# Routed lists in 32 tiles of 256 rows and 7 of 128, rings of six, and the product with low rows last in the shared FFN's chunks

## The chip, the cores and the metric

The kernel runs on one core of one Trainium2 chip. The metric is the device time of one execution in microseconds. Busy times, waits and starts come from one profiled execution, whose times count from its first instruction.

## What is computed

A cross-attention block and a feed-forward block with one expert per token, on 64 sequences of 128 tokens (8,192 tokens, width 128):

```python
x = x + xattn(ctx, ctx, layernorm(x), Wk, Wv, bv, Wq, bq, Wo, bo)     # softmax over 77 keys
h = layernorm(x)
shared = gelu(h @ w1s) * (h @ w2s) @ w3s                                # 128 -> 512 -> 128
idx = argmax(h @ Wg, axis=-1)                                           # one of 8 experts
final = sum over e of where(idx == e, gelu(h @ W1[e]) * (h @ W2[e]) @ W3[e], 0)
x = x + shared + final
```

## The kernel before

**First stage.** The 64 sequences go through in 16 groups of four: attention, residual, second normalisation, choice of the expert, and the shared FFN. For every token, POOL scatters the normalised row into its expert's list in memory (`to_lists`, L516). The shared FFN of a group is cut into four chunks of 128 inner columns (`up`, L1173 to L1175; 64 chunks in all, numbered n; group s = n // 4). The products keep more than one part of float32: weights and rows are split into a high and a low part, and a product is hi x hi, hi x low rows and low weights x hi, three matmuls of 512 columns into one bank, for the gate and for the second factor. ACT writes the high rows (`evac_hi`, L628), DVE subtracts and writes the low ones (`low`, L826). ACT computes gelu (L610), DVE multiplies (`inner`, L836), PE does the down product (`down`, L1184). Order on each engine is the order in which the code is written; semaphores join the engines.

**Between the stages** DVE builds two tables from the lists' lengths by a chain of small operations, each waiting for the one before (`link`): `te`, the expert of each tile, and `to`, the row at which the tile starts. Chunks 53 to 59 of the shared FFN are written in between. ACT and SP pad the end of each list by a DMA (L291). SP loads the first tiles when all list scatters have landed.

**Routed stage.** The lists are worked off in tiles of 256 rows (pairs) or 128 rows (singles): 30 pairs and 11 singles before. A slot of the software pipeline works on three tiles (`slot`, run by `run_routed`): PE turns the input of tile t+2 (`fetch_T`, L1297), makes the up products of t+1 (`r_up`, L1311 to L1313, 24 matmuls of 256 columns for a pair; `s_up`, L1324 to L1326, six of 512 for a single, whose result is turned by `s_turn`, L1333) and the down products of t (`r_down`, L1344). ACT copies the expert's weights (L685) and computes gelu (L693). DVE splits the input (`parts`, L961 and L963), copies w3 (`copy_w3`, L927, its expert read from the table by a register load), multiplies (L933, for a single `s_inner`, L941), and copies results out (`r_out`, L952). POOL adds the rows to the output by an indirect DMA (L557). Every fourth tile is a single (`PERIOD` 4), and so is the last, tile 40. Inputs and outputs stand in rings of eight slots (`RING` 8): SP reloads a slot when its scatter has landed. `run_routed` writes the first ten slots out, then a loop of eight slots in three turns (slots 10 to 33), then the rest. With the last tile PE begins the four chunks of the last group's shared FFN.

Of the kernel before, what the change touches and what calls it, by code (L numbers as in the profile page):

```python
# [11 lines left out]
ALU = mybir.AluOpType  # L12
# [3 lines left out]
P = 128  # L16
# [7 lines left out]
PAIRS = 30  # L24
# [5 lines left out]
RING = 8  # L30
PERIOD = 4
# [12 lines left out]
SPARE_PAIRS = 2  # L44
SPARES = 2 * SPARE_PAIRS + SINGLES
PADS = E + SPARES
# [42 lines left out]
def xattn_moe(nc, x, ctx_t, keys_in, values_in, w1s, w2s, w3s, W1, W2, W3, out):  # L89
# [4 lines left out]
    with ExitStack() as stack:  # L94
# [45 lines left out]
        left = sb("left", [1, E])  # L140
        left_end = sb("left_end", [1, E])
        left_step = sb("left_step", [1, E])
        iota_t = sb("iota_t", [1, PAIRS])
        te_f = sb("te_f", [1, PAIRS])
        to_f = sb("to_f", [1, PAIRS])
# [48 lines left out]
        tcmp = xn[0][0:1, 0:PAIRS * E].rearrange("p (c e) -> p c e", e=E)  # L194
        tskip = xn[1][0:1, 0:PAIRS * E].rearrange("p (c e) -> p c e", e=E)
        scmp, sskip = tcmp[:, 0:SINGLES, :], tskip[:, 0:SINGLES, :]

        def pair_entries(table):
            return table[:, :].rearrange("p (c s) -> p c s", s=PERIOD)[:, 0:PAIRS // (PERIOD - 1), 0:PERIOD - 1]

# [89 lines left out]
        def pad(queue, e, row):  # L290
            queue.dma_start(rows[bass.ds(row, P), :], pads[:, e, :]).then_inc(T.padded, 16)  # L291
# [19 lines left out]
        def _(sp):  # L311
# [36 lines left out]
            for i in range(NG):  # L348
                if i + 2 < NG:
                    if i >= 1:  # L350
                        load_x(i + 2)
                    load_ctx(i + 2)
                for n in halves(i):
                    if n >= 2:
                        load_half(n)
                if 0 <= i - 4 < IN_LOOP:
                    store_base(i - 4)
                if i == 13:
                    sp.dma_start(w3[:, 0:E * NK * D].rearrange("p (s d) -> p s d", d=D),
                                 W3.rearrange("e (k p) d -> p (e k) d", p=P)).then_inc(T.w3_loaded, 16)  # L360
                if i == 14:
                    sp.wait_ge(T.padding_ready, PAD_STEPS + 1)
                    sp.dma_start(out[TOK:TOK + DUMMIES, :].rearrange("(q p) d -> p q d", p=P), pads[:, :, 0:D]
                                 ).then_inc(T.dummies_zero, 16)
                    sp.dma_start(rows[LIST_ROWS:LIST_ROWS + SPARES * P, :].rearrange("(q p) c -> p q c", p=P),
                                 pads[:, E:PADS, :]).then_inc(T.spares_padded, 16)
# [20 lines left out]
            pairs_first = rows_at(to[0:1, 0:PERIOD - 1], mybir.EngineType.SP, LIST_ROWS + (SPARES - 2) * P)  # L387
# [18 lines left out]
            for r in range(RING):  # L406
                sp.wait_ge(scattered[r], landed(r, TILES // RING) + (16 if r == (TILES - 1) % RING else 0))
# [12 lines left out]
        def _(pool):  # L420
# [55 lines left out]
            const(nc.gpsimd.iota(iota_t[:, :], [[1, PAIRS]], base=0, channel_multiplier=0,  # L476
# [91 lines left out]
        def _(act):  # L568
# [130 lines left out]
            def slot(t, s):  # L699
                if t_has(s, 2) and s != -1:  # L700
                    if s == 1:
# [31 lines left out]
        def _(dve):  # L733
# [234 lines left out]
            def link(ins):  # L968
# [13 lines left out]
            link(nc.vector.tensor_copy(pairs_f[:, :], pair_i[:, :]))  # L982
            inner(NK * (NG - 3) + 3)
# [7 lines left out]
            link(nc.vector.tensor_tensor(tskip, tcmp, spare[:, :].unsqueeze(1).to_broadcast([1, PAIRS, E]), ALU.mult))  # L991
# [76 lines left out]
        def _(pe):  # L1068
# [89 lines left out]
            def up(n, which=(0, 1)):  # L1158
# [5 lines left out]
                if k == 0:  # L1164
                    pe.wait_ge(T.lo_ready, s + 1)
                for w in which:
# [7 lines left out]
                    mm(dst, hi, slo[s % 2], start=False, stop=False)  # L1174
                    mm(dst, lo, shi[s % 2], start=False, stop=True).then_inc(done, 1)  # L1175
# [245 lines left out]
```

## Time and profile before

| what | us |
|---|---|
| three runs: lowest, median, highest | 435.47, 436.91, 439.14 |
| the profiled execution | 435.45 |
| its span (first to last instruction) | 433.3 |
| PE busy | 419.3 (97%), 3173 matmuls |
| DVE busy | 283.4 (65%) |
| ACT busy | 266.1 (61%) |
| POOL busy | 289.7 (67%) |

PE is TensorE, DVE VectorE, ACT ScalarE, POOL GpSimd. "Idle before, releaser" names what ended an engine's idle time. In a timeline a matmul's time reaches to its modelled end, so matmuls overlap, and the distance of their starts tells the pace. PEld are PE's weight loads.

### The profile page before, as it was taken

The page shows a single profiled execution, that of the slowest core. Times are in us where ns is not written, and L with a number is a line of the kernel's source. Part 1 is how long each engine was busy: PE and PEld are TensorE (multiplying, and loading weights), DVE is VectorE, ACT ScalarE, POOL GpSimd, SP SyncE. Part 2 cuts the span into 40 slices and gives each one's busy share as a digit, 9 for nine tenths or more (in the row PEclk, how much of TensorE's full clock was granted, in tenths as well). Part 3 has the DMA queues.
Part 4 walks back from the last instruction along what each step waited for, and adds up shares of the span by engine and source line. Part 5 has one row for each costly group of instructions (what it writes and reads, how often), then busy time and mean ns, then how long its engine had stood idle before and what let it go on. Part 6 is the DMA issues. An engine that isn't in the chain of part 4 may idle for free.

```text
span 433.3 us, 10321 instructions
## 1 busy us (share of the span) xinstructions
PE 419.3 (97%) x3173; PEld 382.3 (88%) x3173; DVE 283.4 (65%) x815; ACT 266.1 (61%) x511; POOL 289.7 (67%) x389
## 2 busy tenths in 40 slices
PE   7897999999999999999889999999999999999997
PEld 6776888888888888888777999999999999999986
DVE  2786667666766676667777666666666666576653
ACT  2566665566566656676544576766666766676741
POOL 5878887689778877878753065655756657556661
PEclk9999999999999999999999999999999999999999
DMA  8311233134312331289623334434333334343233
GB/s 256 84 36 30 76 101 114 31 114 107 112 43 90 93 114 47 85 221 311 137 74 91 102 53 57 57 46 61 45 58 53 55 52 58 43 61 42 26 32 61
DMA packets 52827, 36.07 MB, mean 83 GB/s; under 512 B 4144, under 2 KB 48304, under 8 KB 52784
## 3 DMA queue, kind: packets, MB, share of 16 engines
q1 hardware_dynamic: 39792, 26.04, 22.2%
q0 software_dynamic: 12272, 8.89, 14.5%
q10 hardware_dynamic: 720, 0.62, 0.5%
q8 instruction: 21, 0.34, 0.3%
q14 instruction: 22, 0.18, 0.1%
HBM read 19.16 MB, written 16.36 MB: 82 GB/s over the span
## 4 chain that ended last, share of the span: by engine, by line
PE 88%; DVE 5%; ACT 2%; issue 2%; DMA 1%; ACTq 1%; DVEq 0%
PE bank L1184 12%; PE bank L1344 9%; PE bank L1173 7%; PE bank L1311 7%; PE bank L1313 7%; PE bank L1312 7%; PE xy L1344 6%; PE bank L1175 6%; PE bank L1174 6%; PE xy L1146 3%; PE xy L1116 3%; PE bank L1125 3%; PE bank L1133 2%; PE xy L1098 2%; PE bank L1091 1%
## 5 line engine op out<-in xcount | busy, mean ns | idle before, releaser
L557 POOL DMA_INDIRECT y<-row_buf,res x61 | 94.8, 1554 | 59.7 <-issue 22.3
L685 ACT CAST w_t<-w 128x1024 fp32r x82 | 85.3, 1044 | 9.7 <-issue 6.5
L516 POOL DMA_INDIRECT token_rows<-stage,pos x64 | 64.3, 1004 | 23.5 <-issue 16.8
L693 ACT ACTIVATE sge<-bank 128x512 f32<-128x512 f32 x71 | 42.4, 597 | 50.3 <-PE bank L1313 48.1
L1311 PE MATMUL bank<-xh,w_t 128*128 128x256 f32 x240 | 72.6, 302 | 0.0
L1313 PE MATMUL bank<-xh,w_t 128*128 128x256 f32 x240 | 67.5, 281 | 0.0
L1312 PE MATMUL bank<-xl,w_t 128*128 128x256 f32 x240 | 67.3, 281 | 0.0
L933 DVE TENSOR_TENSOR sg<-sge,bank 128x512 f32<-128x512 f32 x60 | 41.2, 686 | 35.2 <-ACT sge L693 30.7
L610 ACT ACTIVATE sge<-bank 128x512 f32<-128x512 f32 x64 | 38.7, 605 | 40.0 <-PE bank L1175 30.7
L836 DVE TENSOR_TENSOR sg<-sge,bank 128x512 f32<-128x512 f32 x64 | 43.8, 685 | 28.9 <-ACT sge L610 20.4
L1184 PE MATMUL bank<-w,sg 128*128 128x128 f32 x480 | 58.9, 276 | 1.3 <-DVE sg L836 1.3
L1184 PEld LDWEIGHTS bank<-w,sg 128*128 128x128 f32 x480 | 56.8, 192 | 3.0 <-DVE sg L836 2.1
L1173 PE MATMUL bank<-parts_s,w 128*128 128x512 f32 x128 | 57.4, 448 | 1.9 <-DVE sg L836 1.1
L1175 PE MATMUL bank<-parts_s,w 128*128 128x512 f32 x128 | 50.4, 394 | 0.0
L1174 PE MATMUL bank<-parts_s,w 128*128 128x512 f32 x128 | 50.1, 392 | 0.0
L1311 PEld LDWEIGHTS bank<-xh,w_t 128*128 128x128 f32 x240 | 45.3, 189 | 0.8 <-DVE sg L941 0.8
L1312 PEld LDWEIGHTS bank<-xl,w_t 128*128 128x128 f32 x240 | 45.6, 190 | 0.0
L1313 PEld LDWEIGHTS bank<-xh,w_t 128*128 128x128 f32 x240 | 45.2, 188 | 0.0
L1344 PE MATMUL bank<-res,sg 128*128 128x128 f32 x328 | 43.4, 275 | 0.1
L1344 PEld LDWEIGHTS bank<-res,sg 128*128 128x128 f32 x328 | 40.7, 191 | 1.6 <-DVE sg L946 0.5
L1173 PEld LDWEIGHTS bank<-parts_s,w 128*128 128x128 f32 x128 | 24.0, 188 | 12.9 <-DVE sg L836 6.6
L927 DVE COPY res<-w 128x512 f32 x41 | 18.0, 440 | 22.8 <-issue 17.1
(186 smaller groups left out, 863.8 us busy)
## 6 DMA issues: line engine op xcount, KB each, us to landing
res<-x SPq DMA_DIRECT2D x16, 256.0 KB, 3.9
raw<-L_ffn_W SPq DMA_DIRECT2D x16, 256.0 KB, 3.5
y<-res SPq DMA_DIRECT2D x16, 256.0 KB, 3.3
res<-token_rows SPq DMA_DIRECT2D x30, 129.0 KB, 2.3
cxT<-ctx_t SPq DMA_DIRECT2D x16, 154.0 KB, 2.2
y<-padding SPq DMA_DIRECT2D x1, 1472.0 KB, 9.6
token_rows<-stage,pos POOLq DMA_INDIRECT x64, 2.4
y<-row_buf,res POOLq DMA_INDIRECT x61, 3.3
```

Source lines behind the costliest of these rows:

```text
L516: nc.gpsimd.indirect_dma_start(rows, bass.IndirectOffsetOnAxis(ap=pos[g % 4][:, j:j + 1], axis=0), stage[g % STAGES][:, j * ROW:(j + 1) * ...
L557: nc.gpsimd.indirect_dma_start(out, bass.IndirectOffsetOnAxis(ap=row_in[t.slot][:, j, D:ROW].bitcast(I32), axis=0), row_out[t.slot][:, j * ...
L685: nc.scalar.copy(w12_t[t.slot % 2][:, w * 2 * F:(w + 1) * 2 * F], w12[:, bass.ds(e * (4 * F) + w * 2 * F, 2 * F)].bitcast(F32)).then_inc(T ...
L836: nc.vector.tensor_tensor(into[:, k * 512:(k + 1) * 512], sge[n % 2][:, :], shared_banks(n)[1][:, :], ALU.mult).then_inc(T.inner_ready, 1)
L1173: mm(dst, hi, shi[s % 2], start=True, stop=False)
L1174: mm(dst, hi, slo[s % 2], start=False, stop=False)
L1175: mm(dst, lo, shi[s % 2], start=False, stop=True).then_inc(done, 1)
L1184: last = mm(bank[1][:, j * D:(j + 1) * D], sg[g % 2][:, k * 512 + j * P:k * 512 + (j + 1) * P], w3[:, (E * NK + k) * D:(E * NK + k + 1) * ...
L1311: mm(dst, hi, xh[q][:, :], start=True, stop=False)
L1312: mm(dst, hi, xl[q][:, :], start=False, stop=False)
L1313: last = mm(dst, lo, xh[q][:, :], start=False, stop=True)
L1344: last = mm(bank[5 + j][:, 0:D], gg[t.slot % 2][:, k * wide + j * P:k * wide + (j + 1) * P], w3_t[t.slot % 2][:, k * D:(k + 1) * D], start ...
```

## The change

- Routed lists: 32 pairs and 7 singles, every sixth tile a single and the last (tile 38) as well; rings of six for inputs and outputs. The unrolled head is then slots 0 to 7, and the loop has six slots in four turns (8 to 31).
- The tables have room for 35 pairs (280 comparisons and not 240). When the lists would leave too many odd halves, the last expert gets one pair more; its list is therefore padded by 256 rows. The counts for this are six small operations on DVE, two of which stood later before, and one is added further on.
- SP loads tiles 3 and 4 by the pair table and waits for the single table ahead of tile 5; it stores the base of group 14 after six loads.
- `up`: the first chunk of a group waits for the high rows, makes hi x hi and low weights x hi, and waits for the low rows ahead of the third matmul.
- `s_turn` of the last tile waits for the output copies of the tile before it, as the others do.

```diff
-PAIRS = 30
+PAIRS = 32
 SINGLES = (TOK + E * (P - 1)) // P - 2 * PAIRS
 TILES = PAIRS + SINGLES
...
-RING = 8
-PERIOD = 4
+RING = 6
+PERIOD = 6
+FIRST_LOADS = 3
...
-SPARE_PAIRS = 2
+SPARE_PAIRS = 3
 SPARES = 2 * SPARE_PAIRS + SINGLES
-PADS = E + SPARES
+FIRST_SPARE = E + 1
+PADS = FIRST_SPARE + SPARES
+PAIR_ENTRIES = (PERIOD - 1) * SINGLES
...
         def pad(queue, e, row):
-            queue.dma_start(rows[bass.ds(row, P), :], pads[:, e, :]).then_inc(T.padded, 16)
+            if e == E - 1:
+                queue.dma_start(rows[bass.ds(row, 2 * P), :].rearrange("(j p) c -> p j c", j=2), pads[:, e:e + 2, :]
+                                ).then_inc(T.padded, 16)
+            else:
+                queue.dma_start(rows[bass.ds(row, P), :], pads[:, e, :]).then_inc(T.padded, 16)
...
-            for k in range(PERIOD - 1):
+            for k in range(FIRST_LOADS):
                 load_tile(tile(0, k), pairs_first[k])
             store_base(NG - 3)
-            sp.wait_ge(T.single_tables, 1)
-            for k in range(PERIOD - 1, RING):
+            for k in range(FIRST_LOADS, RING):
+                if k == PERIOD - 1:
+                    sp.wait_ge(T.single_tables, 1)
                 load_tile(tile(0, k))
             store_base(NG - 2)
...
             link(nc.vector.tensor_copy(pairs_f[:, :], pair_i[:, :]))
+            link(nc.vector.tensor_single_scalar(half_i[:, :], cnt_i[:, :], int(np.log2(P)), ALU.arith_shift_right))
+            link(nc.vector.tensor_copy(halves_f[:, :], half_i[:, :]))
+            link(nc.vector.scalar_tensor_tensor(left[:, :], pairs_f[:, :], -2.0, halves_f[:, :], ALU.mult, ALU.add))
+            link(nc.vector.tensor_reduce(odd[:, :], left[:, :], AX.X, ALU.add))
+            link(nc.vector.tensor_scalar(odd[:, :], odd[:, :], float(E), None, ALU.is_ge))
+            last_e = pairs_f[:, E - 1:E]
+            link(nc.vector.tensor_tensor(last_e, last_e, odd[:, :], ALU.add))
             inner(NK * (NG - 3) + 3)
             low(end)
...
-            link(nc.vector.tensor_tensor(tcmp, iota_t[:, :].unsqueeze(2).to_broadcast([1, PAIRS, E]),
-                                         tend[:, :].unsqueeze(1).to_broadcast([1, PAIRS, E]), ALU.is_ge))
+            link(nc.vector.tensor_tensor(tcmp, iota_t[:, :].unsqueeze(2).to_broadcast([1, PAIR_ENTRIES, E]),
+                                         tend[:, :].unsqueeze(1).to_broadcast([1, PAIR_ENTRIES, E]), ALU.is_ge))
...
-            link(nc.vector.tensor_single_scalar(half_i[:, :], cnt_i[:, :], int(np.log2(P)), ALU.arith_shift_right))
-            link(nc.vector.tensor_copy(halves_f[:, :], half_i[:, :]))
...
             link(nc.vector.scalar_tensor_tensor(left[:, :], taken_e[:, 0:E], -2.0, halves_f[:, :], ALU.mult, ALU.add))
+            link(nc.vector.tensor_scalar(left[:, :], left[:, :], 0.0, None, ALU.max))
...
                 if k == 0:
-                    pe.wait_ge(T.lo_ready, s + 1)
+                    pe.wait_ge(T.hi_ready, s + 1)
...
                     mm(dst, hi, shi[s % 2], start=True, stop=False)
-                    mm(dst, hi, slo[s % 2], start=False, stop=False)
-                    mm(dst, lo, shi[s % 2], start=False, stop=True).then_inc(done, 1)
+                    mm(dst, lo, shi[s % 2], start=False, stop=False)
+                    if k == 0:
+                        pe.wait_ge(T.lo_ready, s + 1)
+                    mm(dst, hi, slo[s % 2], start=False, stop=True).then_inc(done, 1)
...
                 pe.wait_ge(T.r_inner, 2 * t.n + 1)
-                if not (isinstance(t.n, int) and t.n == TILES - 1):
-                    pe.wait_ge(T.r_out, 2 * t.n)
+                pe.wait_ge(T.r_out, 2 * t.n)
```

How the instructions stand now, at three places. First DVE, between the stages, from the conversion of the pair counts on; L836 is the product of chunk 55. Before:

```order
L982 CAST pairs_f<-pair_i 1x8 [waits choice]
L836 TENSOR_TENSOR sg<-sge,bank 128x512 [waits up_ps,gelu_done,choice]
L826 TENSOR_TENSOR parts_s<-xy,parts_s 128x512 [waits hi_ready]
L986 SCALAR_TENSOR_TENSOR tend<-ones_f,pairs_f 1x8
L987 TENSOR_SCALAR spare<-pairs_f 1x8 [waits choice]
L988 TENSOR_TENSOR row_buf<-iota_t,tend 1x240 [waits choice]
L836 TENSOR_TENSOR sg<-sge,bank 128x512 [waits up_ps,down_ps,gelu_done,choice]
L991 TENSOR_TENSOR row_buf<-row_buf,spare 1x240
```

After (line numbers of the changed kernel; L846 is the product of chunk 55, L836 the low rows):

```order
L992 CAST pairs_f<-pair_i 1x8 [waits choice]
L993 TENSOR_SCALAR half_i<-cnt_i 1x8 [waits choice]
L994 CAST halves_f<-half_i 1x8 [waits choice]
L995 SCALAR_TENSOR_TENSOR left<-pairs_f,halves_f 1x8 [waits choice]
L996 TENSOR_REDUCE odd<-left 1x1 [waits choice]
L997 TENSOR_SCALAR odd<-odd 1x1 [waits choice]
L999 TENSOR_TENSOR pairs_f<-pairs_f,odd 1x1 [waits choice]
L846 TENSOR_TENSOR sg<-sge,bank 128x512 [waits up_ps,gelu_done,choice]
L836 TENSOR_TENSOR parts_s<-xy,parts_s 128x512 [waits hi_ready]
L1003 SCALAR_TENSOR_TENSOR tend<-ones_f,pairs_f 1x8
L1004 TENSOR_SCALAR spare<-pairs_f 1x8 [waits choice]
L1005 TENSOR_TENSOR row_buf<-iota_t,tend 1x280 [waits choice]
```

Six small operations now stand between the counts and that product, and the comparison has 280 elements.

Second DVE in the first slot of the routed loop, a few rows behind the loop's branch: from the load of the expert number on, where L927 is the copy of w3 and L941 the product for a single. Before:

```order
L923 TENSOR_LOAD te
L923 ISA x2
L925 ISA
L927 ISA [waits r_down_ps]
L927 COPY res<-w 128x512
L949 REGISTER_ALU
L951 ISA [waits r_down_ps]
L952 COPY row_buf<-bank 128x128 [waits scattered2]
L937 REGISTER_ALU
L941 TENSOR_TENSOR sg<-sge,bank 128x512 [waits r_down_ps,r_up_ps,r_gelu]
```

After:

```order
L933 TENSOR_LOAD te
L933 ISA x2
L935 ISA
L937 ISA [waits r_down_ps]
L937 COPY res<-w 128x512
L940 REGISTER_ALU
L943 TENSOR_TENSOR sg<-sge,bank 128x512 [waits r_down_ps,r_gelu]
```

The product behind the w3 copy in the loop's first slot was that of a single (L941); now it is the first half of a pair's (L943).

Third PE at the first chunk of the shared FFN, the gate's three matmuls and then the second factor's. Before:

```order
L1173 MATMUL bank<-parts_s,w 128x512 [waits w3s_loaded,lo_ready,wsplit_lo,v_sb]
L1174 MATMUL bank<-parts_s,w 128x512
L1175 MATMUL bank<-parts_s,w 128x512
L1173 MATMUL bank<-parts_s,w 128x512
L1174 MATMUL bank<-parts_s,w 128x512
L1175 MATMUL bank<-parts_s,w 128x512
L1190 MATMUL bank<-oh,rest 128x32 [waits ranks_read]
```

After:

```order
L1189 MATMUL bank<-parts_s,w 128x512 [waits w3s_loaded,hi_ready,wsplit_lo,v_sb]
L1190 MATMUL bank<-parts_s,w 128x512
L1193 MATMUL bank<-parts_s,w 128x512 [waits lo_ready]
L1189 MATMUL bank<-parts_s,w 128x512
L1190 MATMUL bank<-parts_s,w 128x512
L1193 MATMUL bank<-parts_s,w 128x512 [waits lo_ready]
L1208 MATMUL bank<-oh,rest 128x32 [waits ranks_read]
```

The first matmul now waits for the high rows, and the third for the low ones.

## Rows read from the trace of the kernel before

**Rows 1.** The page, part 2: busy tenths and granted clock in 40 slices.

```profile
PE   7897999999999999999889999999999999999997
...
PEclk9999999999999999999999999999999999999999
```

**Rows 2.** PE timeline (start us, us, engine line op): fetches, 308 to 334 us.

```profile
308.26 0.38 PE L1297 MATMUL xy<-identwg,res 128*128 128x128 f32 x2
...
311.67 0.38 PE L1297 MATMUL bank<-identwg,res 128*128 128x128 f32 x2
...
316.05 0.38 PE L1297 MATMUL xy<-identwg,res 128*128 128x128 f32 x2
...
320.90 0.27 PE L1297 MATMUL bank<-identwg,res 128*128 128x128 f32 x1
...
325.64 0.38 PE L1297 MATMUL xy<-identwg,res 128*128 128x128 f32 x2
...
329.05 0.38 PE L1297 MATMUL bank<-identwg,res 128*128 128x128 f32 x2
...
333.75 0.38 PE L1297 MATMUL xy<-identwg,res 128*128 128x128 f32 x2
```

**Rows 3.** Timeline, DVE and PE weight loads [idle before <-releaser], slots 14 and 18.

```profile
310.40 0.43 DVE L927 COPY res<-w 128x512 f32 x1 [0.52 <-PE bank L1344]
...
328.16 0.45 DVE L927 COPY res<-w 128x512 f32 x1 [0.79 <-PE bank L1344]
...
329.45 0.19 PEld L1311 LDWEIGHTS bank<-xh,w_t 128*128 128x128 f32 x1 [0.25 <-DVE sg L941]
```

**Rows 4.** PE timeline of the routed end, and a DVE copy of slot 18.

```profile
329.32 0.28 DVE L952 COPY row_buf<-xy 128x128 f32<-128x128 f32 x1
...
413.22 0.27 PE L1297 MATMUL xy<-identwg,res 128*128 128x128 f32 x1
...
419.87 0.60 PE L1333 MATMUL xy<-identwg,sg 128*128 128x128 f32 x4
...
421.69 1.05 PE L1344 MATMUL bank<-res,sg 128*128 128x128 f32 x8
```

**Rows 5.** ACT and PE timelines at the first shared chunk.

```profile
22.56 0.59 ACT L628 CAST parts_s<-xy 128x512 fp32r<-128x512 f32 x1 [0.31 <-PE xy L1155]
...
23.70 1.28 ACT L610 ACT_TABLE_LOAD   x1
...
24.02 0.47 PE L1173 MATMUL bank<-parts_s,w 128*128 128x512 f32 x1 [0.83 <-DVE parts_s L826]
...
24.56 0.40 PE L1175 MATMUL bank<-parts_s,w 128*128 128x512 f32 x1
```

**Rows 6.** DVE, PE and SP timelines between the stages, 228 to 237 us.

```profile
228.39 0.20 DVE L982 CAST pairs_f<-pair_i 1x8 f32<-1x8 int32 x1
229.71 0.69 DVE L836 TENSOR_TENSOR sg<-sge,bank 128x512 f32<-128x512 f32 x1 [1.12 <-ACT sge L610]
...
231.30 0.40 DVE L988 TENSOR_TENSOR row_buf<-iota_t,tend 1x240 f32<-1x240 f32 x1
...
230.45 2.05 PE L1184 MATMUL bank<-w,sg 128*128 128x128 f32 x16 [0.71 <-DVE sg L836]
...
236.25 1.57 SPq L383 DMA_DIRECT2D res<-token_rows  x3
```

**Rows 7.** POOL and SP timelines; page part 6; tile y (ns min/median/max; waits, times).

```profile
322.59 1.54 POOL L557 DMA_INDIRECT y<-row_buf,res  x1 [0.68 <-issue]
...
326.02 9.30 SPq L383 DMA_DIRECT2D res<-token_rows  x3
...
res<-token_rows SPq DMA_DIRECT2D x30, 129.0 KB, 2.3
...
L557 POOL DMA_INDIRECT y<-row_buf,res x61: 1541/1547/1721, 251.3 to 424.0; - x61
...
  DMA y<-res: 18.0, 1
```

More of the change, by code:

```diff
@@ L140, in xattn_moe @@
         left = sb("left", [1, E])
+        odd = sb("odd", [1, 1])
         left_end = sb("left_end", [1, E])
         left_step = sb("left_step", [1, E])
-        iota_t = sb("iota_t", [1, PAIRS])
-        te_f = sb("te_f", [1, PAIRS])
-        to_f = sb("to_f", [1, PAIRS])
+        iota_t = sb("iota_t", [1, PAIR_ENTRIES])
+        te_f = sb("te_f", [1, PAIR_ENTRIES])
+        to_f = sb("to_f", [1, PAIR_ENTRIES])
         te = sb("te", [1, ENTRIES], I32)
@@ L193, in xattn_moe @@
         ws_raw = sg[1][:, 0:2 * F]
-        tcmp = xn[0][0:1, 0:PAIRS * E].rearrange("p (c e) -> p c e", e=E)
-        tskip = xn[1][0:1, 0:PAIRS * E].rearrange("p (c e) -> p c e", e=E)
+        tcmp = xn[0][0:1, 0:PAIR_ENTRIES * E].rearrange("p (c e) -> p c e", e=E)
+        tskip = xn[1][0:1, 0:PAIR_ENTRIES * E].rearrange("p (c e) -> p c e", e=E)
         scmp, sskip = tcmp[:, 0:SINGLES, :], tskip[:, 0:SINGLES, :]
         def pair_entries(table):
-            return table[:, :].rearrange("p (c s) -> p c s", s=PERIOD)[:, 0:PAIRS // (PERIOD - 1), 0:PERIOD - 1]
+            return table[:, :].rearrange("p (c s) -> p c s", s=PERIOD)[:, :, 0:PERIOD - 1]
         def single_entries(table):
@@ L365, in _ @@
                     sp.dma_start(rows[LIST_ROWS:LIST_ROWS + SPARES * P, :].rearrange("(q p) c -> p q c", p=P),
-                                 pads[:, E:PADS, :]).then_inc(T.spares_padded, 16)
+                                 pads[:, FIRST_SPARE:PADS, :]).then_inc(T.spares_padded, 16)
             store_base(NG - 4)
@@ L386, in _ @@
             sp.wait_ge(T.pair_rows, 1)
-            pairs_first = rows_at(to[0:1, 0:PERIOD - 1], mybir.EngineType.SP, LIST_ROWS + (SPARES - 2) * P)
+            pairs_first = rows_at(to[0:1, 0:FIRST_LOADS], mybir.EngineType.SP, LIST_ROWS + (SPARES - 2) * P)
             sp.wait_ge(T.spares_padded, 16)
@@ L406, in _ @@
             for r in range(RING):
-                sp.wait_ge(scattered[r], landed(r, TILES // RING) + (16 if r == (TILES - 1) % RING else 0))
+                last = TILES // RING * RING + r
+                sp.wait_ge(scattered[r], landed(r, TILES // RING) + (0 if last >= TILES else 16 if last == TILES - 1 else 32))
             sp.dma_start(b4(y_last), out_v[:, group(NG - 1), :]).then_inc(T.last_read, 16)
@@ L475, in _ @@
             const(nc.gpsimd.memset(taken_e[:, E:E + 1], float(SPARE_PAIRS)))
-            const(nc.gpsimd.iota(iota_t[:, :], [[1, PAIRS]], base=0, channel_multiplier=0,
+            const(nc.gpsimd.iota(iota_t[:, :], [[1, PAIR_ENTRIES]], base=0, channel_multiplier=0,
                                  allow_small_or_imprecise_dtypes=True))
@@ L700, in slot @@
                 if t_has(s, 2) and s != -1:
-                    if s == 1:
+                    if s == PERIOD - 3:
                         act.wait_ge(T.single_tables, 1)
@@ L987, in _ @@
             link(nc.vector.tensor_scalar(spare[:, :], pairs_f[:, :], -1.0, float(PAD_TILES), ALU.mult, ALU.add))
-            link(nc.vector.tensor_tensor(tcmp, iota_t[:, :].unsqueeze(2).to_broadcast([1, PAIRS, E]),
-                                         tend[:, :].unsqueeze(1).to_broadcast([1, PAIRS, E]), ALU.is_ge))
+            link(nc.vector.tensor_tensor(tcmp, iota_t[:, :].unsqueeze(2).to_broadcast([1, PAIR_ENTRIES, E]),
+                                         tend[:, :].unsqueeze(1).to_broadcast([1, PAIR_ENTRIES, E]), ALU.is_ge))
             inner(NK * (NG - 2))
-            link(nc.vector.tensor_tensor(tskip, tcmp, spare[:, :].unsqueeze(1).to_broadcast([1, PAIRS, E]), ALU.mult))
+            link(nc.vector.tensor_tensor(tskip, tcmp, spare[:, :].unsqueeze(1).to_broadcast([1, PAIR_ENTRIES, E]), ALU.mult))
             link(nc.vector.tensor_reduce(to_f[:, :], tskip, AX.X, ALU.add))
```

## The prediction

> **What bounds the kernel.** I read the page's slices first, then PE's timeline from slot to slot, then what other engines do where PE has a gap. PE is busy in nine tenths of nearly every slice after the first few, and its granted clock is full throughout [rows 1]. In the routed part PE works with nothing between its instructions. One slot of the pipeline runs from one transposition of an input tile (L1297) to the next, and these starts give four kinds of slot [rows 2]: 4.85 us when three pairs follow each other (316.05 to 320.90), 4.74 when a single tile is fetched (320.90 to 325.64), 3.41 when the next tile is a single (308.26 to 311.67) and 4.38 when the tile itself is one (311.67 to 316.05). So the path is the sum of PE's slots, and any other engine counts only where PE waits for it. I look for those places one by one.
>
> **Fewer tiles (the main term).** A period of three pairs and a single takes 4.38 + 4.85 + 4.74 + 3.41 = 17.38 us; a pair is 4.85, so a single is 17.38 - 3 x 4.85 = 2.83, although it has half the rows. Both kernels cover 9,088 rows. Before: 30 pairs and 11 singles. After: 32 and 7. That alone is 4 x 2.83 - 2 x 4.85 = 1.6 us less. Slot by slot, to have the ends right:
> - Before, slots 0 to 37: ten of 4.74, nine of 3.41, nine of 4.38, ten of 4.85 = 166.0. From slot 38 to the last tile's down product 421.69 - 413.22 = 8.5 [rows 4]. Together 174.5.
> - After, slots 0 to 36: seven of 4.74 (33.2), six of 3.41 (20.5), six of 4.38 (26.3), eighteen of 4.85 (87.3) = 167.2. Slot 37 is a slot of 3.41 without a fetch (0.14), 3.27.
> - The last single's turn has a new wait: PE may not write bank 6 before DVE has copied the previous pair's second output. Slot 18 has the same order: PE is through with the pair's second down product at 329.05, where the next fetch starts [rows 2]; DVE's copy starts at 329.32 and ends at 329.60 [rows 4]; PE sees a DVE result 0.05 us after its end (230.40 to 230.45, [rows 6]). So 0.6 us of waiting with nothing between. Behind it in PE's queue stand the first shared chunk and the last down product, the same 421.69 - 419.87 = 1.8 as before. Slot 37 to the end: 3.27 + 0.6 + 1.8 = 5.7. Together 172.9.
> The difference is 1.6 again: the new wait replaces the smaller gaps that two singles in a row leave in the old tail.
>
> **The loop's first slot.** Before, the rolled loop starts at slot 10 and has eight slots, so its first slot is one whose next tile is a single. That is the shortest slot, and DVE comes out of its branch late: its w3 copy starts after 0.79 us of idle time at 328.16 against 0.52 at 310.40 in the middle of the loop, the product for the single (L941) comes that much later, and PE's next weights wait 0.25 us for it [rows 3]. Slot 19 is 333.75 - 329.05 = 4.70 long instead of 4.38 [rows 2]; slots 11 and 27 have the same. So 3 x 0.31 = 0.9 us are lost. After, the loop starts at slot 8 with six slots, and its first slot has pairs ahead and behind and is 1.4 us longer; the single's product comes in its third slot. There are four turns now, but a late DVE is covered by a slot of 4.85. I take the whole 0.9 as gained. Ends: 0.9 gained, or four stalls of 0.31 instead of three, 0.3 lost.
>
> **The low product last.** The waits for the high part and the low part fall together except in the first shared chunk: PE starts it at 24.02 after 0.83 idle for DVE's low part, while ACT's high part is ready at 23.15 [rows 5]. Now two products go ahead of that wait; they take 24.56 - 24.02 = 0.54 us, and with something for the restart PE is 0.45 us earlier from there. ACT's table load ends at 24.98 and holds the first gelu, so that one stays; the following gelus wait for PE and come earlier. I take 0.4 us, ends 0 and 0.5. For the other 15 groups the parts are ready when the chunk comes, and I give a wait that is already met no price. The number of weight loads is the same.
>
> **DVE's tables between the stages.** Six small operations now stand ahead of the product of chunk 55 (L836 at 229.71). The last old one ends at 228.59 and took 0.20; at that price six take 1.2 us and end at 229.8. That product started at 229.71 anyhow, after 1.12 us idle for ACT, which is issuing padding DMAs; so 0.1 us of six operations shows, and PE, which waits for this product before its down product at 230.45, is that much later [rows 6]. The cover is ACT's stall; without it, 1.2 would show. The four table operations of 240 elements take 0.40 each; at 280 at most 0.07 more each, 0.3 in all. They feed the tile loads, whose first leaves at 236.25, behind the last list scatter and not behind the table, and the product of chunk 57, whose reader has time. Two operations leave the later chain and one comes. I take 0.15 us of loss; ends 0 and 1.5.
>
> **Rings of six.** A slot's input buffer is reloaded when its scatter has landed. Tile 16's slot ends at 320.90; its second scatter starts at 322.59, and the load that it releases leaves at 326.02 and lands 2.3 later: 7.4 us after the slot's end [rows 2, 7]. With eight slots the fetch comes five slots later, with six three, at the shortest 3.41 + 4.38 + 4.85 = 12.6. So 5.2 us are left, and the change costs nothing here. A scatter takes 1.55 us, and in a row of pairs there are 2.4 for each. SP stores the last base group after six loads and not eight, so POOL starts no later. The doubled last padding DMA and the zero store of 22 instead of 23 blocks lie ahead of or in the 18.0 us in which POOL waits for that base group [rows 7].
>
> The scatters took 1541 to 1721 ns with a median of 1547 [rows 7], beside DVE copies. The Trainium skill (SBUF — State Buffer, on the shared port pair and the "DVE blocks DMA" trap) speaks against the shorter ring: a GpSimd DMA cannot write its descriptors while DVE runs a two-port copy, and it gives about 620 ns alone and 3100 ns overlapped. By an estimate from that page two scatters would be 5 us later and use up the 5.2. The trace shows at most 0.17 us.
>
> **Sum.** 1.6 + 0.9 + 0.4 - 0.15 = 2.75 us off. The profiled execution took 435.45 (span 433.3, 2.15 around it), so it would take 432.7. It is 1.5 below the median of the three runs; the four executions that I have (435.45, 435.47, 436.91, 439.14) have their median at 436.2, and I forecast 436.2 - 2.75 = 433.5.
>
> **Rivals.**
> - The loop stall stays: the branch costs PE something in any slot. For it: one branch more. Against: PE's own branch shows no gap, only DVE's. 2.75 - 1.2 = 1.5 off, 434.7. Chance 0.13.
> - The tables are not covered, because ACT is let go earlier when everything ahead is 0.4 earlier, or the last table row feeds a tile load. Up to 1.3 more: 434.8. Chance 0.12.
> - Slower: the ring of six starves PE. Place: the fetch (L1297) waits for its load. It decides once the 7.4 us become 12.6, by slower scatters or by POOL falling behind with five pairs in a row. Each turn of the ring then costs the excess, and there are 5.5 turns; to be over 1% slower it must cost 7.2 us, an excess of 1.3, so a chain of 13.9 us. 441 then. For it: POOL has 0.9 us free per scatter and five pairs in a row. Against: the 5.2 us of slack, and POOL's idle time before its scatters (0.68 at 322.59). Chance 0.05.
> - The high-first order gives nothing because another engine sets the pace of the first stage: 433.9. Chance 0.10.
> - The forecast: 0.60.
>
> **Numbers.** 433.5 us. The small rivals reach 434.8, all unknown costs at their bad ends 436.5 (1.2 + 1.35 + 0.4 more), and the spread of the runs shown is 3.7; the good end is 0.1 beyond the sum, and with the fastest execution as base 432.7, with 1 us for what I have not seen, 431.7. Range 431.6 to 436.8. A measurement of this kernel can tell 1%, 4.4 us, from no change. The sum is 0.6%, so most cases lie within: 0.79. Faster by more needs 1.6 us that I do not see, or luck in the base: 0.16. Slower by more is the starving ring: 0.05.
>
> **What would show it.** Right: slots of 4.85, 4.74, 3.41 and 4.38 as before, none of 4.7 with a single in it; 39 tiles; about 173 us from slot 0's fetch to the last down product; the first chunk's start near 23.2; the product of chunk 55 right behind the small operations, its idle time for ACT gone; one gap of 0.6 us before the last turn. Wrong: PE idle before L1297 for a DMA, a gap at each loop turn, or a first stage that ends no earlier than now.

## The result and the profile after

The changed kernel took **431.2 us** (median of four executions, 430.46 to 432.2) against 436.92 (435.47 to 439.14) for the kernel before; the ratio is 0.9874, interval 0.9842 to 0.9906. The forecast was 433.5 and its range began at 431.6, so the time lies below it. In the four sets of executions beside the experiments the kernel before had medians of 435.31 (25 executions), 435.59 (17), 435.89 (23) and 435.04 (6); against about 435.4 the gain is 4.2 us, where the sum had 2.75.

The page of the changed kernel, parts 2 and 5. They answer to [rows 1]: PE is as busy as before and its clock as full.

```profile
PE   7898999999999999999989999999999999999997
...
PEclk9999999999999999999999999999999999999999
...
L1330 PE MATMUL bank<-xl,w_t 128*128 128x256 f32 x256 | 71.5, 279 | 0.0
```

The starts of the fetches in PE's timeline of the changed kernel, which answer to [rows 2]:

```profile
308.52 0.38 PE L1315 MATMUL xy<-identwg,res 128*128 128x128 f32 x2
...
313.32 0.27 PE L1315 MATMUL bank<-identwg,res 128*128 128x128 f32 x1
...
318.02 0.38 PE L1315 MATMUL xy<-identwg,res 128*128 128x128 f32 x2
...
321.42 0.38 PE L1315 MATMUL bank<-identwg,res 128*128 128x128 f32 x2
...
325.78 0.38 PE L1315 MATMUL xy<-identwg,res 128*128 128x128 f32 x2
```

By these starts the slots are 4.80, 4.70, 3.40 and 4.36 us; over the whole routed part the slots with three pairs take 4.81 us, and 4.83 behind a single. The two kinds of the prediction that this answers to were 4.85 and 4.74, and it took them as unchanged. That is the unforeseen part of the result.

The weight loads of the routed part that waited, in the list of waits. Columns: us in total, times, longest. The kernel before:

```profile
PEld bank L1311 <- DVE sg L941: 0.8, 3, 0.3
```

After, the three waits at the loop's turns are gone, and the last turn has its new one. PE itself (not its loads) waits once:

```profile
PE xy L1350 <- DVE row_buf L962: 0.5, 1, 0.5
```

The first shared chunk, PE's timeline after, against 24.02 in [rows 5]; hi x hi and the low weights' product now go first:

```profile
23.23 0.47 PE L1189 MATMUL bank<-parts_s,w 128*128 128x512 f32 x1
23.54 0.40 PE L1190 MATMUL bank<-parts_s,w 128*128 128x512 f32 x1
23.87 0.50 PE L1193 MATMUL bank<-parts_s,w 128*128 128x512 f32 x1
```

Between the stages, DVE's and PE's timelines after, which answer to [rows 6]: the last of the six new small operations, the product of chunk 55 behind it, for which DVE still waits 0.16 us on ACT, and PE's down product.

```profile
228.37 0.15 DVE L999 TENSOR_TENSOR pairs_f<-pairs_f,odd 1x1 f32<-1x1 f32 x1
228.67 0.69 DVE L846 TENSOR_TENSOR sg<-sge,bank 128x512 f32<-128x512 f32 x1 [0.16 <-ACT sge L620]
...
229.41 2.05 PE L1202 MATMUL bank<-w,sg 128*128 128x128 f32 x16 [0.90 <-DVE sg L846]
```

The routed end, which answers to [rows 4]: the last single's turn after its wait, and the last tile's down product.

```profile
415.14 0.63 PE L1350 MATMUL xy<-identwg,sg 128*128 128x128 f32 x4 [0.47 <-DVE row_buf L962]
...
416.98 1.05 PE L1361 MATMUL bank<-res,sg 128*128 128x128 f32 x8
```

PE's starts cut both spans into three pieces (us):

| piece | before | after | less | predicted |
|---|---|---|---|---|
| up to slot 0's fetch | 246.02 | 244.99 | 1.03 | 0.25 |
| routed part, to the last down product | 175.67 | 171.99 | 3.68 | 2.5 |
| from there to the end | 11.6 | 11.7 | -0.1 | 0 |
| span | 433.3 | 428.7 | 4.6 | 2.75 |

### The profile page after: what moved, and what is told of

Same layout as the page of the kernel before. It is cut to its first block, busy times and chain, and to the rows that moved or that the text cites. A ratio compares the mean times of both kernels' runs of the same rounds, so it can differ in the third digit from the quotient of the medians.

```text
span 428.7 us, 10296 instructions
## 1 busy us (share of the span) xinstructions
PE 415.6 (97%) x3181; PEld 380.3 (89%) x3181; DVE 278.5 (65%) x810; ACT 263.1 (61%) x507; POOL 289.2 (67%) x389
## 4 chain that ended last, share of the span: by engine, by line
PE 87%; DMA 4%; DVE 4%; issue 2%; ACT 2%; POOL 1%; DVEq 0%; POOLq 0%; SPq 0%; ACTq 0%
PE bank L1202 11%; PE bank L1361 8%; PE bank L1329 7%; PE bank L1330 7%; PE bank L1331 7%; PE bank L1189 7%; PE xy L1361 7%; PE bank L1193 6%; PE bank L1190 6%; PE xy L1162 3%; PE xy L1132 3%; PE bank L1141 3%; PE bank L1149 2%; PE xy L1114 2%; PE bank L1107 1%
## 5 line engine op out<-in xcount | busy, mean ns | idle before, releaser
L567 POOL DMA_INDIRECT y<-row_buf,res x65 | 101.1, 1555 | 64.2 <-DVE row_buf L962 39.0
L695 ACT CAST w_t<-w 128x1024 fp32r x78 | 81.6, 1047 | 10.5 <-issue 7.5
L526 POOL DMA_INDIRECT token_rows<-stage,pos x64 | 64.1, 1001 | 23.2 <-issue 16.7
L1329 PE MATMUL bank<-xh,w_t 128*128 128x256 f32 x256 | 77.1, 301 | 0.0
L1330 PE MATMUL bank<-xl,w_t 128*128 128x256 f32 x256 | 71.5, 279 | 0.0
L1331 PE MATMUL bank<-xh,w_t 128*128 128x256 f32 x256 | 71.3, 279 | 0.0
L943 DVE TENSOR_TENSOR sg<-sge,bank 128x512 f32<-128x512 f32 x64 | 43.9, 686 | 37.9 <-ACT sge L703 37.8
L846 DVE TENSOR_TENSOR sg<-sge,bank 128x512 f32<-128x512 f32 x64 | 43.9, 685 | 28.5 <-ACT sge L620 20.2
L1329 PEld LDWEIGHTS bank<-xh,w_t 128*128 128x128 f32 x256 | 48.3, 189 | 0.0
L1330 PEld LDWEIGHTS bank<-xl,w_t 128*128 128x128 f32 x256 | 48.3, 189 | 0.0
L1331 PEld LDWEIGHTS bank<-xh,w_t 128*128 128x128 f32 x256 | 48.1, 188 | 0.0
L1361 PE MATMUL bank<-res,sg 128*128 128x128 f32 x312 | 41.2, 275 | 0.0
L1361 PEld LDWEIGHTS bank<-res,sg 128*128 128x128 f32 x312 | 38.5, 191 | 0.9 <-DVE sg L943 0.3
L1361 PE MATMUL xy<-res,sg 128*128 128x128 f32 x256 | 33.7, 274 | 0.0
```

The source lines that it names most:

```text
L526: nc.gpsimd.indirect_dma_start(rows, bass.IndirectOffsetOnAxis(ap=pos[g % 4][:, j:j + 1], axis=0), stage[g % STAGES][:, j * ROW:(j + 1) * ...
L567: nc.gpsimd.indirect_dma_start(out, bass.IndirectOffsetOnAxis(ap=row_in[t.slot][:, j, D:ROW].bitcast(I32), axis=0), row_out[t.slot][:, j * ...
L695: nc.scalar.copy(w12_t[t.slot % 2][:, w * 2 * F:(w + 1) * 2 * F], w12[:, bass.ds(e * (4 * F) + w * 2 * F, 2 * F)].bitcast(F32)).then_inc(T ...
L846: nc.vector.tensor_tensor(into[:, k * 512:(k + 1) * 512], sge[n % 2][:, :], shared_banks(n)[1][:, :], ALU.mult).then_inc(T.inner_ready, 1)
L1329: mm(dst, hi, xh[q][:, :], start=True, stop=False)
L1330: mm(dst, hi, xl[q][:, :], start=False, stop=False)
```

## The experiments

"Routed part" is the second row of that table for each run. It hardly varies between executions of like code (175.67 in the kernel before, 175.54 in the first experiment, whose routed code is the same), while the first piece does by 0.8 us and more. So each term is read on the stretch that holds it, and the whole time decides only where the text says so. ACT's first cast of the shared FFN's high rows starts anywhere from 21.8 to 23.5 us; it is at 23.2 to 23.5 in the four profiles with a granted clock of 0.992, whose dip lies in the first slices.

**The product order alone, and everything but it.** Edit of the first, in `up` of the kernel before; the second takes the same lines back in the changed kernel:

```diff
-pe.wait_ge(T.lo_ready, s + 1)
+pe.wait_ge(T.hi_ready, s + 1)
...
-mm(dst, hi, slo[s % 2], start=False, stop=False)
-mm(dst, lo, shi[s % 2], start=False, stop=True).then_inc(done, 1)
+mm(dst, lo, shi[s % 2], start=False, stop=False)
+if k == 0:
+    pe.wait_ge(T.lo_ready, s + 1)
+mm(dst, hi, slo[s % 2], start=False, stop=True).then_inc(done, 1)
```

> The kernel before, with the changed order of the three products in up() alone (wait for the high rows, low rows last). Theory 1 (only the first chunk of the first stage gains, and the rest of the stage passes it on): the first chunk starts near 23.2 and not 24.02, every later group 0.5 to 0.6 us earlier, the span 0.5 us less (432.8). Theory 2 (the gain of the first stage was 1.0 us because DVE's operations for group 15 no longer meet POOL's weight split): DVE L781 at 211 takes 0.19 and not 0.96, and slot 0 starts 1.0 to 1.3 us earlier (244.8 and not 246.0). Rival: the order gains nothing, 433.3.

> The changed kernel with the old order of the three products. If the gains add up: 0.5 us slower than the change (429.2), and 1.0 slower if the first stage's second gain goes with it (429.8). The routed stage, 172.0 us from slot 0's fetch to the last down product, stays as it is, and pair slots stay at 4.81 us. Rival: the routed stage changes with it.

Measured: 435.32 against 435.31, ratio 0.9995 (0.9979 to 1.0011); and 431.21, ratio 0.9896 (0.9873 to 0.992), with a routed part of 172.01. The changed kernel had 431.2. PE does start the first chunk 0.8 us earlier (24.19 in this profile, against 25.00 in the one of the first experiment on the weights' place below, which has the old order and the same early dip), but slot 0's fetch comes 0.1 later (246.96 against 246.84). So the order's effect is under what the whole times can tell.

Two stretches of all eighteen profiles show where it goes. One reaches from ACT's first cast of high rows to PE's first product of chunk 48, the other from there to the first product of chunk 52. Their ends in PE's and ACT's timelines, the kernel before first (its cast is at 22.56, [rows 5]):

```profile
198.33 0.48 PE L1173 MATMUL bank<-parts_s,w 128*128 128x512 f32 x1
...
220.37 0.48 PE L1173 MATMUL bank<-parts_s,w 128*128 128x512 f32 x1
```

```profile
22.50 0.59 ACT L638 CAST parts_s<-xy 128x512 fp32r<-128x512 f32 x1 [0.31 <-PE xy L1171]
...
197.81 0.48 PE L1189 MATMUL bank<-parts_s,w 128*128 128x512 f32 x1
...
219.17 0.48 PE L1189 MATMUL bank<-parts_s,w 128*128 128x512 f32 x1
```

| stretch (us) | before | after | old order, 8 profiles | new order, 10 profiles |
|---|---|---|---|---|
| ACT's first cast to chunk 48 | 175.77 | 175.31 | 175.70 to 175.92 | 174.88 to 175.37 |
| chunk 48 to chunk 52 | 22.04 | 21.36 | 21.65 to 22.15 | 21.36 to 22.95 |

The ranges of the first stretch don't meet: the new order is worth 0.5 to 0.6 us as far as chunk 48. The second stretch varies by 1.6 us for reasons of its own and covers that in a single profile; of the 1.03 us that the first piece is shorter, 0.5 are the order and 0.7 are this stretch.

**The weights moved.** Pair slots of 4.80 instead of 4.85 need PE's pair products to go faster, and neither the products nor their order there are touched. What is touched is where things lie: the tables and the padding tensor have other sizes, and `w12_t`, the copies of the expert's weights that PE loads, starts at byte 194,912 of each partition instead of 195,296, while the tiles' inputs `xh`, `xl` stay at 170,112. A tensor that nobody uses puts the weights of the kernel before where they stand modulo 256 bytes after (32 columns, 128 bytes), and another those of the changed kernel where they stood before (96 columns):

```diff
+sb("filler", [P, 32])
 w12_t = [sb(f"w12_t{i}", [P, 4 * F], F32R) for i in range(2)]
```

> The kernel before, with 128 unused bytes in front of the two buffers of split expert weights, so that they stand at the same offset in a 512-byte stretch as in the changed kernel. In the change a pair slot takes 4.81 us and not 4.85, about 1 us over the stage. Theory A (where the weights stand in SBUF sets the pace): slots of 4.81, the span about 1 us less, 432.3. Theory B (it is something else: the place of the instructions, or the pattern of the tiles): 4.85 and 433.3.

> The changed kernel with 384 unused bytes there, so that the buffers stand at exactly the address of the kernel before. Theory A: slots of 4.85, 1 us slower than the change, 429.7. Theory B: 4.81 and 428.7.

Measured: 434.69, ratio 0.9979 (0.9963 to 0.9994), routed part 174.58 against 175.54 to 175.67: 1.0 us gained by nothing but a place. And 432.44, ratio 0.9923 (0.9897 to 0.9949), routed part 172.76 against 171.99: 0.8 lost. A pair's products carry it, a little in each of their three lines. Page part 5, the line of the low rows, with busy us and mean ns, first of the kernel before with moved weights, then without:

```profile
L1313 PE MATMUL bank<-xl,w_t 128*128 128x256 f32 x240 | 67.0, 279 | 0.0
```

```profile
L1312 PE MATMUL bank<-xl,w_t 128*128 128x256 f32 x240 | 67.3, 281 | 0.0
```

**The loop's first slot.** The kernel before with its loop one slot later, so that a turn begins behind the single's short slot; the changed kernel with its loop two slots later, so that a turn begins where the next tile is a single:

```diff
-first = RING + 2
+first = RING + 3     # the other kernel: RING + 4
```

> The kernel before with eleven slots written out ahead of the routed loop and not ten, so that the loop's first slot is the one whose own tile is a single and no longer the one whose next tile is. Theory (the loop's branch on DVE costs PE 0.3 us only in the shortest slot): slots 11, 19 and 27 take 4.38 to 4.45 us and not 4.68 to 4.70, the routed part is 0.9 us shorter (174.8 from slot 0's fetch to the last down product, before 175.7), the time 0.2% less. Rival (each loop turn costs PE 0.3 us wherever it begins): the same three losses in slots 11, 19, 27 or next to them, 175.7.

> The changed kernel with ten slots ahead of the loop and not eight, so that the loop's first slot is again the one whose next tile is a single, in four turns. Theory: four slots of 4.66 in place of 4.36 (11, 17, 23, 29), the routed part 1.2 us longer (173.2, the change 172.0). Rival: no difference, 172.0.

Measured: routed part 174.86 against 175.67 (0.8 less), and 173.17 against 171.99 (1.2 more, four turns at 0.3). The whole times, 435.46 (0.9996, 0.9979 to 1.0012) and 431.57 (0.9906, 0.9883 to 0.9929), can't tell so little. The weight loads' waits in the changed kernel with the moved loop:

```profile
PEld bank L1329 <- DVE sg L951: 1.1, 4, 0.3
PEld xy L1350 <- DVE sg L951: 0.6, 1, 0.6
```

Four waits of 0.3 us, one for each turn. In the kernel before with the moved loop the waits for L941 are gone, and the fetches tell what the turn costs there:

```profile
329.79 0.38 PE L1297 MATMUL bank<-identwg,res 128*128 128x128 f32 x2
...
334.30 0.38 PE L1297 MATMUL xy<-identwg,res 128*128 128x128 f32 x2
```

4.51 us instead of 4.70, and 4.38 would be free of it. That is the longest of the three: by the starts, the turns begin with slots of 4.39, 4.51 and 4.44 us where they had 4.68, 4.69 and 4.67, so 0.7 us of 0.9 are gained in these slots and 0.2 stay.

**What was costed at nothing: the doubled padding DMA and the ring.** The two edits are the last expert's 256 rows of padding sent first of SP's and not last, and rings of twelve (with four output buffers more):

```diff
-for e, row in enumerate(rows_at(...), start=SIDE_PADS):
+for e, row in reversed(list(enumerate(rows_at(...), start=SIDE_PADS))):
```

```diff
-RING = 6
+RING = 12
```

> The changed kernel, SP issuing its five padding DMAs from the last expert to the fourth, so that the one of 256 rows goes first and not last. In the change the first tile's load waits 0.8 us for padding, and PE 0.76 us for that load. Theory (the doubled padding DMA, landing last, holds the first load): PE's wait before the first fetch falls to 0.3 or less, slot 0 starts 0.4 us earlier, 0.1% less time. Rival (the list scatters hold it anyway): the wait moves to the scatters and 0.1 us is gained at most.

> The changed kernel with input and output rings of twelve slots and not six (the loop then has twelve slots in one turn). Theory (a ring of six never holds PE): pair slots 4.81, the routed part 172.0 to 172.1, the same time within 0.2%. Rival (the shorter ring costs something small in many slots): shorter slots and a routed part under 171.7.

In the changed kernel SP's first tile load waits for that padding, and PE for the load:

```profile
SPq L400 <- DMA token_rows<-padding: 0.8, 1, 0.8
```

```profile
238.15 0.41 PE L1315 MATMUL xy<-identwg,res 128*128 128x128 f32 x2 [0.76 <-DMA res<-token_rows]
```

With the padding first the wait is 0.5:

```profile
SPq L400 <- DMA token_rows<-padding: 0.5, 1, 0.5
```

PE's wait for the load falls from 0.76 to 0.2, as expected, but slot 0 doesn't start the expected 0.4 us earlier by it: from the start of chunk 59's second factor to slot 0's fetch it takes 8.43 us in the kernel before, 8.44 in the changed one and 8.40 with the padding first. The time is 430.96, ratio 0.9892 (0.987 to 0.9914), and the routed part 172.00. SP also waited 0.5 for padding with the kernel before's padding code (in the experiment with its loop at slot 11), so it is not the doubling alone. Rings of twelve: 431.02, ratio 0.9901 (0.9875 to 0.9928), routed part 172.13. The ring of six costs nothing, as predicted; none of PE's waits in the routed part names a tile load, with either ring.

**All but the tiles.** The kernel before with the new product order, the loop at slot 11 and the filler of 32 columns, the three edits shown above together.

> The kernel before with its 41 tiles and rings of eight, but with everything else that the change brought by design or by accident: low rows last, the routed loop not beginning at the slot ahead of a single (eleven slots written out), and the expert weights 128 bytes further. If the parts add up: the routed part is 175.7 - 1.1 (weights) - 0.8 (loop) = 173.8, which leaves 1.8 us for the fewer tiles (1.6 by the sum); the time 0.5% less than before, the change 1.1% less. Rival (four singles fewer are worth more or less than the sum says): the routed part under 173.4 or over 174.2.

Measured: 433.31, ratio 0.9946 (0.9926 to 0.9966), routed part 173.95. From there to the changed kernel (171.99) only tiles and ring are left, with the last turn's wait that comes with them: 2.0 us, where the expectation had 1.8 and the prediction 1.6. The slots tell where it lies. This version's loop still loses 0.15 and 0.09 us in its second and third turn (slots of 4.51 and 4.45 in place of 4.36), the changed kernel's none: 0.24. And the changed kernel's period of six takes 26.90 us, the period of four 17.28 here; the two pairs between them are 4.81 each, a single is 17.28 - 3 x 4.81 = 2.85, and 4 x 2.85 - 2 x 4.81 = 1.8.

**What about the place.** Six more runs moved the weights by other steps, or the inputs `xh` and `xl` and the weights together. Each has one or both of these lines, with the columns in the table below:

```diff
+sb("filler_x", [P, 32])
 xh = [sb(f"xh{i}", [P, R], F32R) for i in range(2)]
...
+sb("filler", [P, N])
 w12_t = [sb(f"w12_t{i}", [P, 4 * F], F32R) for i in range(2)]
```

> The kernel before with 64 unused bytes in front of the expert weights' buffers (start 195,360: 32 past a multiple of 256; before 224 past it, in the change and with 128 bytes 96 past it). If the pace follows the place within 256 bytes there may be a third value; if only some places are slow, pair slots of 4.81 and a routed part of 174.6. Rival: 4.85 and 175.7.

> The kernel before with 256 unused bytes there (start 195,552: again 224 past a multiple of 256, but in the other half of 512). If the pace follows the place within 256 bytes: slots of 4.85, routed part 175.7 as before. If it follows the place within 512, or if any move helps: 4.81 and 174.6.

> The changed kernel with 160 unused bytes there, so that both buffers start at a multiple of 256 bytes. If 96 past a multiple is as good as any place: pair slots 4.81 and a routed part of 172.0. If whole multiples are better still: 4.79 or less and up to 1 us off. If the fast place was luck: up to 4.85 and 173.

> The kernel before with 128 unused bytes in front of the split input buffers xh and xl: these and all behind them, the expert weights too, stand 128 bytes further (weights 96 past a multiple of 256, inputs 0 past; before 224 and 128). If the weights' own place sets the pace: pair slots 4.81, routed part 174.6. If it is their distance from the inputs, which stays: 4.85 and 175.7.

> The same with 128 more bytes in front of the weights, so that they stand 256 bytes further than before (224 past a multiple of 256) and the inputs 128. Own place: 4.85 and 175.7. Distance from the inputs: 4.81 and 174.6.

> The changed kernel with 64 unused bytes in front of the expert weights (160 past a multiple of 256; the change 96). So far a half of a pair's products took 1.287 us at 96, 1.302 at 224, 1.309 at 0 and 1.315 at 32. If the cost falls towards the middle between the bad places, 160 is as good as 96 or better: slots of 4.81 or less, routed part 172.0 or less. Rival: 96 is one good place among bad ones, and 160 costs up to 2 us.

> The changed kernel with 224 unused bytes there (64 past a multiple of 256). Between 32 (1.315) and 96 (1.287): about 1.30, pair slots 4.85, routed part 172.9. Rival: as good as 96, 172.0.

Measured, from the fastest pace to the slowest, with the distance from the start of `xh` to that of `w12_t`, modulo 256 bytes. "Eleven steps" is the mean time in us from the modelled end of the first of a half's twelve products to that of the last, over 60 or 64 halves of PE's timeline. (From start to start the first step is 0.20 us in every version; the ten behind it carry the same differences, 0.1172 us each at a distance of 224 and 0.1195 at 160.)

| kernel | filler columns | distance | eleven steps | routed part | time |
|---|---|---|---|---|---|
| changed | none | 224 | 1.286 | 171.99 | 431.2 |
| before | 32 | 224 | 1.288 | 174.58 | 434.69 |
| before | 32 and x 32: inputs +128, weights +256 | 224 | 1.285 | 174.46 | 434.92, one run |
| changed | 56 | 192 | 1.296 | 172.60 | 430.71, one run |
| changed | 96 | 96 | 1.296 | 172.76 | 432.44 |
| changed | 16 | 32 | 1.299 | 172.69 | 432.4 |
| before | none | 96 | 1.302 | 175.67 | |
| before | x 32 only: both +128 | 96 | 1.303 | 175.62 | 435.85, one run |
| before | 64 | 96 | 1.304 | 175.61 | 435.06, one run |
| changed | 40 | 128 | 1.309 | 173.42 | 432.37 |
| before | 16 | 160 | 1.315 | 176.31 | 435.68, one run |

Two runs decide between the weights' own place and the distance. With inputs and weights both 128 bytes on, the weights stand modulo 256 where they are fast in the kernel with the filler of 32 columns alone, yet the pace is the slow one (1.303); with the weights 128 bytes further still they stand where they are slow in the kernel before, yet the pace is the fast one (1.285). So it is not the weights' own place but their distance from the inputs or from something that moved with the inputs: `filler_x` also moves `row_buf` and the small tensors behind it, which PE's products don't read. Not every place was foreseen: the changed kernel at distances of 32 and 128 might have been as fast as at 224 (172.0), and was 0.7 and 1.4 us slower. The page rows of the two, slow and fast:

```profile
L1313 PE MATMUL bank<-xl,w_t 128*128 128x256 f32 x240 | 67.3, 280 | 0.0
```

```profile
L1314 PE MATMUL bank<-xl,w_t 128*128 128x256 f32 x240 | 67.0, 279 | 0.0
```

And the slowest in the changed kernel, at a distance of 128:

```profile
L1331 PE MATMUL bank<-xl,w_t 128*128 128x256 f32 x256 | 72.4, 283 | 0.0
```

The whole times agree where there are enough of them: at 128 and at 32 the changed kernel has ratios of 0.992 (0.9891 to 0.9949) and 0.9939 (0.9922 to 0.9957), where the changed kernel had 0.9874 and its version with the old order 0.9896. The kernel at 192, with its one run of 430.71, has a first piece of 244.53, half a microsecond shorter than usual, and a routed part 0.6 longer than the changed kernel's; so no version is shown to be faster than the changed kernel.

## Why the prediction missed

**The step that failed** is in "Fewer tiles": slots of 4.85 and 4.74 were carried over as they were, and "slots of 4.85, 4.74, 3.41 and 4.38 as before" was to show it right. They are 4.80 to 4.83 and 4.70. Nothing in the instruction order speaks of it: the change shrinks and grows small tensors ahead of the weights' copies and so moves these by 384 bytes, from a distance of 96 to 224 modulo 256, the best of the six tried. That is luck, not part of what the change does. Its size: 1.0 us in the kernel before (174.58 against 175.6), 0.8 back in the changed one (172.76). At the old distance the changed kernel's routed part is 172.76, and the sum said 172.9.

**The base** was the other part: 436.2 from four executions, where 71 later ones have medians of 435.0 to 435.9. 435.4 - 2.75 - 1.0 = 431.7, and the measured 431.2 is half a microsecond from that. The terms, read on their stretches, cover it: the routed part is 2.9 less at the old distance (175.67 - 172.76), where the sum had 2.5; the place gives 0.8; the order gives 0.5 and not 0.4. Together 4.2, and 435.4 - 4.2 = 431.2. That close an agreement is partly chance, since the medians of one kernel differ by 0.85. Half of the 0.4 in the routed part is a reading: three written-out slots of the kernel before (3, 7 and 35) take 4.44, 4.47 and 4.44 us and not 4.38. The profiled execution as base would have given 432.7 and missed by the place and this.

**Step by step.**
- Fewer tiles, 1.6: right in mechanism, and 0.2 too small. Of the 2.0 measured with everything else equal, 1.8 are the tiles, with a pair of 4.81 and a single of 2.85 instead of 4.85 and 2.83; the rest is what the moved loop still loses.
- The loop's first slot, 0.9: right. 0.8 when the loop of the kernel before is moved, 1.2 when the stall is put into the four turns of the changed one. The rival that the branch costs PE something in any slot has the turns of 4.39, 4.51 and 4.44 against 4.38 for it, in a slot behind a single, 0.07 a turn in the mean; in the changed kernel's turns it shows nothing (they begin with slots of 4.81, like those around them).
- Low product last, 0.4: the start came at 23.23, predicted near 23.2, and 0.5 to 0.6 us are still there at chunk 48. The whole time doesn't show it: the interval reaches from 0.9 us off to 0.5 on. So the rival "gives nothing because another engine sets the pace" is wrong for the stretch to chunk 48, and open for what is left of it at the end.
- The tables, 0.15 of loss: not seen. DVE's 1.12 us of idle time for ACT is 0.16 now, and the six operations, 1.1 us together, fill the rest; ACT is still what comes last, so none of them shows, where the prediction had 0.1. PE waits 0.90 for this product where it waited 0.71.
- Rings of six: right; so the slower rival falls. POOL's scatters take 1547 ns in the median and 1687 at most in the changed kernel, and the 29 of 65 that run beside a copy of w3 are no slower in the median than the others (1547 and 1544).
- The last turn's wait, 0.6: 0.47 of idle time.
- Up to slot 0: 1.03 less and 0.25 predicted. 0.5 are the order, and 0.7 lie between chunks 48 and 52, where the same code differs by as much between executions: luck of the profile. The padding DMA was costed at nothing and is now what SP's first load waits for last (0.8 us, where before it was the last list scatter); PE's wait for that load is longer by 0.6, and slot 0's fetch no later for it (8.44 us against 8.43 from chunk 59).

## What to carry to other kernels

Read a change in the sizes of on-chip tensors as a change in where the hot operands lie: here it was worth 0.8 to 1 us of 435, as much as the loop's term, and a filler tensor of 64 to 384 bytes a partition tests it in one run. Take the base from as many executions as there are, since a median of four was 0.8 us off, a third of the sum. And measure terms under 1 us on the stretch that holds them (here from one PE start to another, good to 0.1 us), not on whole times.

## What was not expected of the hardware

**PE's pace follows the distance of its operands.** In a row of products of 256 columns with a weight load each, the step from end to end is 1.286 / 11 = 0.1169 us at a distance of 224 and 1.315 / 11 = 0.1195 at 160, 2.2% apart, with full clock and no wait in either. The Trainium skill (SBUF — State Buffer, "SBUF: two separate sides") says that within the engine side only the port pair of DVE and GpSimd causes contention and that PE never waits on anyone. Whether the difference lies in PE's own two reads or in another engine's access at the same time is told in part by the last three steps of a tile's second half, taken only where neither ACT nor DVE works (7 to 21 cases of each step in a profile). They take 361 ns together at a distance of 128 and 355 at 160, against 353 at 224: there PE is slower with both idle. But at 96 in the kernel before they take 353 too, although its mean step is 0.1185 us against 0.1172; what it loses, it loses in the steps ahead of these, most of which run beside ACT's copies of the weights or DVE's work. So a wait of PE for another engine isn't excluded for that pair of kernels, and that sentence of the Trainium skill is neither shown nor refuted here. Whether it is the load or the product that takes longer, or why distances of 96 give 1.296 in one kernel and 1.302 in the other, stays open.

**Small DVE operations wait for POOL.** A product of two inputs with 32 elements takes 0.19 us in the changed kernel; the same one in the kernel before takes 0.96 and ends as POOL's conversion ends. Timelines of DVE and of POOL, before, and then the same two after:

```profile
211.83 0.96 DVE L781 TENSOR_TENSOR is_best<-is_best,weight 128x32 f32<-128x32 f32 x1
```

```profile
211.14 0.97 POOL L516 DMA_INDIRECT token_rows<-stage,pos  x1 [0.30 <-issue]
212.10 0.64 POOL L484 CAST w<-raw 128x512 fp32r<-128x512 f32 x1
```

```profile
211.09 0.19 DVE L791 TENSOR_TENSOR is_best<-is_best,weight 128x32 f32<-128x32 f32 x1
```

```profile
211.28 0.61 POOL L494 CAST w<-raw 128x512 fp32r<-128x512 f32 x1
```

Before, DVE's product came at 211.83, with POOL in a scatter and then in the conversion, and ended at 212.79, as the conversion did at 212.74. The next product of two inputs does the same with POOL's next operation, ending at 214.14 and 214.09:

```profile
213.12 1.02 DVE L789 TENSOR_TENSOR oh<-is_best,win 128x32 bf16<-128x32 f32 x1
```

```profile
212.82 1.27 POOL L486 TENSOR_TENSOR w<-raw,w 128x512 fp32r<-128x512 f32 x1
```

After, the first product came 0.1 us before the recorded end of a scatter (211.19) and was done at 211.28, when the conversion began. The rule of the Trainium skill (SBUF — State Buffer, "SBUF: two separate sides") on the shared port pair (an operation that holds it blocks the other engine's for its whole length, DVE's when it has two inputs from SBUF and POOL's reads SBUF) agrees with the ends. That the conversion went ahead of a product that had begun to wait is not in the rule.

Such collisions are not what makes the first stage's end vary. In eight of the eighteen profiles neither of the two products is held (0.19 to 0.34 us each), and the stretch from chunk 48 to chunk 52 takes 21.36 to 22.59 us; in the ten others the first is held (0.48 to 0.96 us), and it takes 21.62 to 22.95. The first experiment had this as its second theory: its L781 took 0.19 us, and slot 0 started no earlier.
